# Graph network kernel: phase 2 reads x by rank itself, and three loads of SyncE stand first in their slots

## The diff under test

The array `x_by_rank` and the copies into it are gone, so that phase 1 only stores its table. Phase 2 reads each group of x straight from the input in four transfers of one block, at addresses read from the list. Phase 2's load stands first in SyncE's slot, ahead of the table stores and of the state store, which also swap places. In the rank loop the load of x stands ahead of the store of the table.

```diff
-        x_rank = dram("x_by_rank", [GROUPS, P, W4])
...
-        TURN = {"in": [64, 0, 32, 16, 16, 16, 32], ...
-                "sv": [0, 64, 16, 16, 16, 16, 0], ...
+        TURN = {"in": [64, 0, 64, 16, 16, 16, 32], ...
+                "sv": [0, 0, 16, 16, 16, 16, 0], ...
...
-            staggered(sp, [(3, store0), (1, rows_for(s_ho))])
+            staggered(sp, [(1, rows_for(s_ho)), (3, store0)])
...
-            def placed1(i, b):
-                g = 2 * i + b
-                sp.wait_ge(s_t1, g + (at(1, "t1") + 1))
+            staggered(sp, [(5, placed(1, tabs[1], T1, (s_t1, "t1"), st))])
+
+            def load2(i, b):
+                g = 2 * i + b
+                need(sp, s_var, g + (at(2, "var") - 1))
                 stand(sp)
-                to = spots(g)
-                for j, r in enumerate(to):
-                    sp.dma_start(tabs[1][ds(r, P), :], q(T1[:, b, :])[:, j, :]).then_inc(st[b], 16)
-                for j, r in enumerate(to):
+                for j, r in enumerate(spots(g)):
                     if isinstance(g, int) and g == GROUPS - 1 and j >= 2:
                         part = slice((j - 2) * (REST // 2), (j - 1) * (REST // 2))
-                        sp.dma_start(q(x_rank[g])[part, 2, :], rest(2)[part]).then_inc(sv[b], 16)
+                        sp.dma_start(q(XB[:, b, :])[part, 2, :], rest(2)[part]).then_inc(in_[b], 16)
                         continue
-                    sp.dma_start(q(x_rank[g])[:, j, :], a["x"][ds(r, P), :]).then_inc(sv[b], 16)
-
-            staggered(sp, [(5, placed1)])
-            kept(1, "sv", sv)
-
-            def load2(i, b):
-                g = 2 * i + b
-                need(sp, s_var, g + (at(2, "var") - 1))
-                stand(sp)
-                sp.dma_start(XB[:, b, 0:2 * P], x_rank[g][:, 0:2 * P]).then_inc(in_[b], 16)
...
-                sp.dma_start(XB[:, b, 2 * P:4 * P], x_rank[g][:, 2 * P:4 * P]).then_inc(in_[b], 16)
-
-            staggered(sp, [(6, whole_rows(2, states[2], T2, (s_t2, "t2"), sv)), (6, placed(2, tabs[0], T1, (s_t1, "t1"), st)), (1, load2)])
+                    sp.dma_start(q(XB[:, b, :])[:, j, :], a["x"][ds(r, P), :]).then_inc(in_[b], 16)
+
+            staggered(sp, [(1, load2), (6, placed(2, tabs[0], T1, (s_t1, "t1"), st)), (6, whole_rows(2, states[2], T2, (s_t2, "t2"), sv))])
```

More of the change, by code:

```diff
@@ L257, in program @@
                "mma": [0, 0, 0, 0, 1, 0, 1], "hid": [0, 0, 0, 0, 1, 0, 1]}
-        TURN = {"in": [64, 0, 32, 16, 16, 16, 32], "late": [0, 0, 0, 0, 16, 0, 16], "st": [16, 64, 64, 64, 64, 64, 64],
-                "sv": [0, 64, 16, 16, 16, 16, 0], "sh": [0, 0, 0, 16, 0, 16, 0]}
+        TURN = {"in": [64, 0, 64, 16, 16, 16, 32], "late": [0, 0, 0, 0, 16, 0, 16], "st": [16, 64, 64, 64, 64, 64, 64],
+                "sv": [0, 0, 16, 16, 16, 16, 0], "sh": [0, 0, 0, 16, 0, 16, 0]}
         def at(d, w):
@@ L425, in kept @@
                     sp.wait_ge(sems[k], turns(d + 1, what))
-            def placed1(i, b):
-                g = 2 * i + b
-                sp.wait_ge(s_t1, g + (at(1, "t1") + 1))
-                stand(sp)
-                to = spots(g)
-                for j, r in enumerate(to):
-                    sp.dma_start(tabs[1][ds(r, P), :], q(T1[:, b, :])[:, j, :]).then_inc(st[b], 16)
-                for j, r in enumerate(to):
-                    if isinstance(g, int) and g == GROUPS - 1 and j >= 2:
-                        part = slice((j - 2) * (REST // 2), (j - 1) * (REST // 2))
-                        sp.dma_start(q(x_rank[g])[part, 2, :], rest(2)[part]).then_inc(sv[b], 16)
-                        continue
-                    r = nc.s_assert_within(r, 0, (FULL - 1) * P, skip_runtime_bounds_check_because="the last two ranks are the last two blocks")
-                    sp.dma_start(q(x_rank[g])[:, j, :], a["x"][ds(r, P), :]).then_inc(sv[b], 16)
-            staggered(sp, [(5, placed1)])
-            kept(1, "sv", sv)
+            staggered(sp, [(5, placed(1, tabs[1], T1, (s_t1, "t1"), st))])
             def load2(i, b):
@@ L448, in load2 @@
                 stand(sp)
-                sp.dma_start(XB[:, b, 0:2 * P], x_rank[g][:, 0:2 * P]).then_inc(in_[b], 16)
-                if isinstance(g, int) and g == GROUPS - 1:
-                    sp.dma_start(q(XB[:, b, :])[0:REST, 2, :], rest(2)).then_inc(in_[b], 16)
-                    return
-                sp.dma_start(XB[:, b, 2 * P:4 * P], x_rank[g][:, 2 * P:4 * P]).then_inc(in_[b], 16)
-            staggered(sp, [(6, whole_rows(2, states[2], T2, (s_t2, "t2"), sv)), (6, placed(2, tabs[0], T1, (s_t1, "t1"), st)), (1, load2)])
+                for j, r in enumerate(spots(g)):
+                    if isinstance(g, int) and g == GROUPS - 1 and j >= 2:
+                        part = slice((j - 2) * (REST // 2), (j - 1) * (REST // 2))
+                        sp.dma_start(q(XB[:, b, :])[part, 2, :], rest(2)[part]).then_inc(in_[b], 16)
+                        continue
+                    r = nc.s_assert_within(r, 0, (FULL - 1) * P, skip_runtime_bounds_check_because="the last two ranks are the last two blocks")
+                    sp.dma_start(q(XB[:, b, :])[:, j, :], a["x"][ds(r, P), :]).then_inc(in_[b], 16)
+            staggered(sp, [(1, load2), (6, placed(2, tabs[0], T1, (s_t1, "t1"), st)), (6, whole_rows(2, states[2], T2, (s_t2, "t2"), sv))])
             kept(2, "sv", sv)
```

## The program it belongs to

```python
edge_index = jnp.stack([src, dst])
h = jnp.maximum(_layernorm(x, axis=-1), 0.0)
x = x + _L0_gnn_ref(h, src, dst, W1, b1, W2, b2)      # two graph convolutions
h = jnp.maximum(_layernorm(x, axis=-1), 0.0)
x = x + _L1_gnn_ref(h, W, b, src, dst)
h = jnp.maximum(_layernorm(x, axis=-1), 0.0)
x = x + _L2_gnn_ref(h, src, dst, ...)                 # two SAGE convolutions
h = jnp.maximum(_layernorm(x, axis=-1), 0.0)
x = x + _L3_gnn_ref(h, edge_index, edge_weight, ...)

def _graph_conv(x, W, b, src, dst, norm_src, norm_dst, n_nodes):   # in _L0_gnn_ref
    h = x * norm_src[:, None] @ W
    msgs = jnp.take(h, src, axis=0)
    agg = jax.ops.segment_sum(msgs, dst, num_segments=n_nodes)
    return agg * norm_dst[:, None] + b
```

## Where the time went without the edit

| what | value |
| --- | --- |
| median of 3 runs | 7134.57 us |
| the profiled execution: time / span | 7134.38 / 7132.6 us |
| granted TensorE clock over the span | 0.83 |
| busy: PE, PEld, VectorE (DVE), ScalarE (ACT), GpSimd (POOL) | 4644.4, 3322.5, 3439.7, 3080.6, 3199.3 us |
| share in the chain that ended last: SyncE's queue (SPq), "issue", PE | 24%, 21%, 18% |

### Its profile

One profiled execution on the slowest core, in us unless ns is written; L12 is line 12 of the kernel. 1 busy time (PEld: TensorE's weight loads), 2 busy tenths in 40 slices (PEclk: granted clock), 3 DMA queues, 4 the chain that ended last, 5 costly groups with the idle time before them and its releaser, 6 DMA issues.

```text
span 7132.6 us, 136722 instructions
## 1 busy us (share of the span) xinstructions
PE 4644.4 (65%) x23129; PEld 3322.5 (47%) x23130; DVE 3439.7 (48%) x11290; ACT 3080.6 (43%) x6571; POOL 3199.3 (45%) x3244
## 2 busy tenths in 40 slices
PE   4556665566647766566559999967666166655667
PEld 1133333455436555355447776645555144443444
DVE  7864444333217766566533333245554144544455
ACT  7933332244325554354423333335444044444446
POOL 0025443445544455445643334444454655555541
PEclk9878877799879998777779999989887577777778
DMA  2212222233334444466544444446665344444444
GB/s 75 74 47 73 69 65 55 63 100 102 98 84 132 140 136 130 137 189 182 166 119 129 133 134 133 122 133 193 194 182 178 87 124 139 140 133 136 138 129 135
DMA packets 1061001, 879.24 MB, mean 123 GB/s; under 512 B 134328, under 2 KB 866000, under 8 KB 1060924
## 3 DMA queue, kind: packets, MB, share of 16 engines
q1 hardware_dynamic: 960572, 697.60, 32.4%
q0 software_dynamic: 100352, 180.83, 10.5%
HBM read 491.13 MB, written 412.40 MB: 127 GB/s over the span
## 4 chain that ended last, share of the span: by engine, by line
SPq 24%; issue 21%; PE 18%; another core or an unknown queue 11%; DVE 3%; ACT 3%; DMA 1%; ACTq 1%; DVEq 0%; POOL 0%; POOLq 0%
PE banks L1002 4%; PE banks L965 4%; SPq L440 4%; SPq L401 4%; SPq L467 4%; SPq L433 2%; SPq L410 2%; SPq L283 2%; PE banks L990 2%; PE banks L991 2%; SPq L310 1%; SPq L419 1%; PE banks L956 1%; PE banks L1015 1%
## 5 line engine op out<-in xcount | busy, mean ns | idle before, releaser
L564 POOL DMA_INDIRECT M<-table_a,six x1176 | 1203.8, 1024 | 1074.1 <-PE banks L965 634.3
L965 PE MATMUL banks<-M,OH 128*128 x9408 | 1428.4, 311 | 378.7 <-issue 272.5
L965 PEld LDWEIGHTS banks<-M,OH 128*128 128x128 f32 x9408 | 1342.6, 223 | 574.9 <-issue 550.9
L564 POOL DMA_INDIRECT M<-table_b,six x784 | 780.6, 996 | 911.2 <-PE banks L965 637.7
L653 ACT ACTIVATE AG<-banks x1176 | 633.5, 591 | 1235.0 <-remote 823.3
L1311 DVE TENSOR_TENSOR OH<-lane,dstrel 128x1024 f32<-128x1024 f32 x588 | 720.2, 1225 | 759.3 <-remote 395.3
L956 PE MATMUL banks<-zero_h 128*128 128x512 f16 x1176 | 411.9, 437 | 769.0 <-ACT AG L653 425.5
L559 POOL DMA_INDIRECT edges_by_block<-pack,pos_i x392 | 376.1, 959 | 809.9 <-DVE pos_i L1184 687.2
L653 ACT ACTIVATE T<-banks 128x512 f32<-128x512 f32 (+1 forms) x588 | 297.2, 523 | 950.1 <-DMA table_b<-T 337.8
L564 POOL DMA_INDIRECT M<-table_pairs,six x392 | 404.8, 1033 | 536.7 <-DVE ES L1395 417.9
L883 PE MATMUL banks<-ident,HO 128*128 128x128 f32 x2352 | 420.6, 308 | 263.6 <-ACT HO L670 111.3
(11 more groups left out here) (270 smaller groups left out, 8058.8 us busy)
## 6 DMA issues: line engine op xcount, KB each, us to landing
XB<-state SPq DMA_DIRECT2D x392, 256.0 KB
state<-T SPq DMA_DIRECT2D x196, 256.0 KB
table_a<-T SPq DMA_DIRECT2D x784, 64.0 KB
state<-Z SPq DMA_DIRECT2D x196, 256.0 KB
h_turned<-HT SPq DMA_DIRECT2D x196, 256.0 KB
table_pairs<-T SPq DMA_DIRECT2D x392, 128.0 KB
M<-messages SPq DMA_DIRECT2D x98, 512.0 KB
XB<-in_x SPq DMA_DIRECT2D x390, 128.0 KB
```

Source lines behind the costliest of these rows:

```text
L564: nc.gpsimd.indirect_dma_start(out=M[:, slot, :], out_offset=None, in_=table, in_offset=bass.IndirectOffsetOnAxis(ap=idx, axis=0)).then_in ...
L965: last = mm(banks[:, ds(sums_at[k], P)], OH[:, b * US + k, :], source[:, ds(rows_at[k], P)], start=False, stop=False, skip_group_check=True)
```

## Forecast, written ahead of the run

The prediction took SyncE's issue order to bound the kernel where the change acts. Phase 0's -120, phase 1's -110 and phase 2's +155 us summed to -75 us, about 7055 us; it predicted 7050 us, between 6900 and 7190.

## Timing with the edit

Run time went up by 0.6%.

The changed kernel takes 7181.56 us (median of 38 runs) against 7144.35 us of the kernel before (38 runs); the ratio is 1.006 with a 95% interval of 1.0044 to 1.0075. It is slower by 0.6%, where a faster kernel (7050 us) was forecast. The profiled executions have spans of 7193.2 and 7132.6 us, 60.6 us apart, somewhat more than the medians (37 us). Two loads of x now stand at the head of their slot, in the rank loop and in phase 2; the title counts three.

The account below looks back on a forecast made before the run.

Parts of the forecast that it names:

- Rank loop: Phase 0: load ahead of store removes most of the 3.35 us wait; slot 7.7 to perhaps 6.5 us, about -120 us.
- the circle of store, load and norming: Phase 0: ScalarE copies to T, then the table store issues, then the load of x, for which the norming waits 3.35 us.
- Phase 1: SyncE's queue is the whole chain; without x's copies TensorE and ScalarE set the pace, 7.7 to 6.6 us, about -110 us.
- Phase 2: SyncE's queue is most of the chain; two loads go, four come, list read again; slot 7.5 to about 9.1 us, +155 us.
- Having the load first in phase 2's slot does not help: Phase 2: load placed first gains nothing once SyncE's issuing itself is the limit; no size given.
- Sum: Whole kernel: -120, -110 and +155 us together give -75 us, about 7055 us.
- The strongest way to slower: Phase 2's added instructions all run stalled, slot 10.5 us, while phases 0 and 1 give back only 150 us: about 7280 us.

## Review

### Why the prediction was wrong

The change was forecast to save about 94 us (7050 against 7144 us) and cost 37 us (difference of the medians; ratio 1.006, 1.0044 to 1.0075). The time lies inside the range of 6900 to 7190 us, the direction does not hold. The main cause of the outcome is twofold: what phase 1 gained, phase 2 paid back in SyncE's issue time (-100.9 and +115.3 us in the traces), and the rank loop, from which 120 us were to come, gave nothing, because GpSimd's scatters of the edges run beside it and TensorE's signals came late instead: with the scatters moved away no signal was late, and the changed kernel's loop fell from 788.4 to 419.4 us.

- **Rank loop: with the load of x ahead of the table store the loop would fall from 7.7 to about 6.5 us a group, -120 us.** This is the step that failed. The wait itself was read rightly and did vanish, 293.6 us of it to nothing. But the circle of store, load and norming was taken for what makes a group last 7.7 us, with ordinary engine work (TensorE, VectorE) as the next limit. The slot that the prediction read lasted 6.5 us with its wait of 3.35 us in it (763.00 to 769.46 us), which is already the pace forecast for the loop without the wait. The mean of 7.7 us came from late signals on top: 23 groups of some 10.7 us, 21 of them late at their first column, among others of 6.6 us. In the changed kernel the wait for x went, and late signals (waits of over 1.2 us from a group's first ranking matmul to VectorE's read of it) rose from 101 to 294 us in sum; the loop went from 746.9 to 788.4 us. With this one line changed in the kernel before, the kernel got slower, ratio 1.0047 (1.0012 to 1.0081). With the scatters moved behind the loop no signal was late, and the loop took 605.0 us in the old order (6.2 us a group) and 419.4 us in the new: the line is worth 186 us there, and nothing beside the scatters. How much it costs beside them is less sure than the first two traces suggest: in single traces the old order's loop took 741 to 772 us, the new order's 761 and 788 us. The trace of before had the sign: VectorE's 144.0 us of "remote" idle time, for which I had no term.
- **Phase 1: without the copies of x SyncE no longer sets the pace, -110 us.** It held: -100.9 us between the two traces. SyncE's four issues a group fewer are the cause: before, the chain of phase 1 was SyncE's queue and "issue" alone, and after, SyncE waited 280.1 us between 1400 and 2020 us for ScalarE's T. What sets the new pace of 6.6 us a group was not tested.
- **Phase 2: four loads in place of two and a second reading of the list, +155 us.** The mechanism held, the size was too large: +115.3 us. With the rank loop in its old order and two plain loads in place of the four by rank, which leaves out the ordering of x, the phase fell by 105.7 us and the kernel to a ratio of 0.9873 (0.9829 to 0.9916). A group grew by 1.2 us and not by 1.6 us. The term's parts as written give more still, 7.5 - 1 + 2.36 + 0.5 = 9.4 us and not 9.1, before any share of stalls. The stalls did not grow with the count of instructions: SyncE's instructions of 0.69 to 0.73 us sum to 166 us of the 660 us from 2180 us on before, and to 127 us of the 770 us from 2130 us on after.
- **Having the load first in phase 2's slot does not help.** It held. With x read by rank and the loads last in the slot VectorE waited 119.7 us for x, and between TensorE's first sums of phases 2 and 3 passed 896.5 us, against 889.7 us with them first.
- **Sum.** The three terms give -75 us, which from 7134.57 us is 7060 us; 7055 us was written.
- **The strongest way to slower** was named in phase 2 (7280 us). The kernel got slower another way: phase 2 cost less than forecast, and the rank loop failed.

With the measured terms the sum is +41.5 - 100.9 + 115.3 = +55.9 us, against 60.6 us between the two spans.

How the scatters hold TensorE's signals stays open, and so does why the new order falls into it more often. TensorE's matmuls did not merely run late: in one late wait of the changed kernel (matmul at 927.42 us, VectorE's read at 934.98 us) the semaphore's increments for two columns came 0.05 us apart, and the second column's three matmuls, whose rows start 0.17 us apart, don't fit between them. Both columns' matmuls had thus run before the first signal came, so the signals were held; for how much of the 7.6 us is not shown. In the whole loop 39 increments came less than 0.1 us after the one ahead, and none with the scatters moved away. Nor was it tried whether fewer or longer scatters would hold them less. In phases 1 and 2 GpSimd gathers table rows beside the same engines, and in phase 1 of the changed kernel VectorE has 218.6 us of "remote" idle time in front of one instruction (1400 to 2020 us); no run took the gathers away, so whether it is the same effect is not shown.

Call a group of four ranking columns late when VectorE reads its first column more than 1.2 us after that column's last matmul. Most of the changed kernel's late groups (31 of 49) were released 1.0 to 1.9 us after the end of a run of scatters. The Trainium skill (Perfetto Trace Analysis, "DMA Instruction — SWDGE (GPSIMD)") says that such a row ends when the last core has written its descriptors, and not when the data has moved. The trace agrees: in that wait the last scatter's row ends at 933.27 us and its last packet at 934.04 us. The release came 0.94 us after that packet; over the 49 late groups it came 0.0 to 2.3 us after the last landed packet of a scatter, 0.8 us in the median. That is near the landing, but at no fixed distance from it.

### What to carry to other kernels

A wait that a reordering removes is worth its time only if nothing else holds the same loop; so price the idle time with an unnamed releaser ("remote") too, and look at what runs beside it when it ends, before counting the gain. Compare the slot that was read with the loop's mean: 6.5 us against 7.7 us said that something else made up the difference. Where one queue issues everything, moving a transfer from one phase to another moves its issue time with it: copies that are dropped in one place save about what the finer reads cost in the other (1.1 us a group for two more issues and a reading of addresses). An experiment that takes the neighbour away (here the scatters) shows in one trace which of two idle times was the limit.

### What the runs showed of the hardware

- Beside GpSimd's indirect scatters, TensorE's completion signals for a group's first ranking column arrived up to 10.3 us after the start of the matmul's row (7.9 us where the fourth group is left out). In 16 of the 49 late groups of the changed kernel ScalarE's copy of the transposes, which waits for TensorE too, started within 0.1 us of VectorE's read, in 32 it started 0.6 to 4.2 us ahead of it. With no scatter running the signals took 0.4 to 0.6 us in all groups but the loop's first three, in both runs that moved them. In the changed kernel the loop mostly alternates between a group of about 6 us and one of about 11 us.
- The scatters themselves were not slowed by their neighbours: 962 ns in the median beside the rank loop and 962 ns alone (means 963 and 1014 ns). The Trainium skill (SBUF — State Buffer, "SBUF: two separate sides") warns of the opposite case, certain operations of VectorE locking GpSimd out so that it can't write descriptors. These numbers show no sign of it, and here it is VectorE and ScalarE that wait.
- The granted clock fell with the waiting. Around one late signal of the changed kernel it was 1.00 (2.4 GHz) up to 932.4 us, when TensorE had been idle since about 928.7 us, and 0.50 (1.2 GHz) from there to 939.2 us. From 500 to 850 us it was 0.80 in the changed kernel and 1.00 with the scatters moved away, as these two rows show (the times after the stretch are its length and the busy times of TensorE's matmuls, its weight loads, VectorE, ScalarE and GpSimd; the last three columns are clock, share of the DMA engines, GB/s). The first matmul after that signal takes 0.51 us, and those before it 0.33 us. The Trainium skill (TensorE: Matmul & The Clock Gate, "What's actually happening") says that the low clock is the default state and that activity lifts it; the trace agrees, since the fall came after the idle time. The clock does not tell the two orders apart: from 500 to 850 and from 850 to 1030 us the kernel before had 0.85 and 0.73, the changed one 0.80 and 0.82.

```profile
500.00:850.00 350.00, 203.75 (x1036) 132.15 (x1037) 159.26 (x692) 117.23 (x261) 167.94 (x175) 0.80 0.26 67
```

```profile
500.00:850.00 350.00, 311.53 (x1952) 187.63 (x1950) 301.30 (x1301) 213.22 (x492) 0.00 (x0) 1.00 0.44 122
```
